# Attention row maxima: two heads' products in the array's row halves, one maximum over two banks

## What was changed

A maximum job covers both heads: two products with 64 rows of contraction each (rows 0 to 63 for head 0, rows 64 to 127 for head 1, the high parts alone), into two neighbouring banks, and one VectorE maximum over both. There are 30 such jobs a pair in place of 60. The slots have one or two in turn in place of three, and at most one job, or a v projection with the maximum behind it, stands ahead of the values; the second maximum stands behind them. A maximum of pairs 1 to 5 takes both banks of the ring of two. The eight banks are one tensor.

```diff
-    maxima_jobs = [("max", hd, t, *BLOCKS[g], g) for hd in range(2) for t in range(NT) for g in range(3)]
+    maxima_jobs = [("max", t, *BLOCKS[g], g) for t in range(NT) for g in range(3)]
     MAX_SLOTS = SLOTS - QK_JOBS - 4
     V_TILES = 2
-    V_AT = (1, 3, 5, 7, 9)
+    V_AT = (0, 4, 8, 10, 12)
+    assert len(maxima_jobs) * 2 == MAX_SLOTS * 3
     for n in range(MAX_SLOTS):
-        count = -(-len(maxima_jobs) // (MAX_SLOTS - n))
-        todo.append([maxima_jobs.pop(0) for _ in range(count)])
+        todo.append([maxima_jobs.pop(0) for _ in range(1 + n % 2)])
         if n in V_AT:
             todo[-1].insert(0, ("v", 2, V_AT.index(n)))
...
-    LEAD_BANKS = 8
+
+    banks_of, freed_by = [[] for _ in range(PAIRS)], [[] for _ in range(PAIRS)]
+    users, turn = {}, 0
+    for i in range(PAIRS):
+        for n, job in enumerate(jobs_of[i]):
+            count = 2 if job[0] == "max" else 1
+            ring = range(8) if i == 0 else range(6, 8)
+            at = turn % len(ring)
+            if at + count > len(ring):
+                turn, at = turn + 1, 0
+            banks = [ring[at + j] for j in range(count)]
+            turn += count
+            banks_of[i].append(banks)
+            freed_by[i].append(max((users[b] for b in banks if b in users), default=0))
+            users.update({b: i * JOBS + n + 1 for b in banks})
...
+        def both_banks(i, n, w):
+            first = banks_of[i][n][0] * 512
+            return s.banks[:, first:first + 1024].rearrange("p (h n) -> p h n", h=2)[:, :, 0:w]
...
-                    ins = dve.tensor_reduce(maxima[0:rows(t), hd * NT + t, g:g + 1], bank[0:rows(t), 0:w], AX.X, ALU.max)
+                    ins = dve.tensor_reduce(maxima[:, :, :].rearrange("p (h t) g -> p h t g", h=2)[0:rows(t), :, t, g],
+                                            both_banks(i, n, w)[0:rows(t), :, :], AX.X, ALU.max)
...
-                if i >= 1:
-
-                    pe.wait_ge(job_dve, i * JOBS + n - 1)
-                elif n >= LEAD_BANKS:
-
-                    pe.wait_ge(job_dve, n - LEAD_BANKS + 1)
+                if freed_by[i][n]:
+
+                    pe.wait_ge(job_dve, freed_by[i][n])
...
-                    ins = pe.matmul(bank[0:rows(t), 0:w], q1[:, i % 2, hd, t * P:t * P + rows(t)],
-                                    k1[:, i % 2, hd, at:at + w], start=True, stop=True)
+                    for hd in range(2):
+                        dims = slice(hd * HD, (hd + 1) * HD)
+                        ins = pe.matmul(both_banks(i, n, w)[0:rows(t), hd, :],
+                                        q1[dims, i % 2, hd, t * P:t * P + rows(t)], k1[dims, i % 2, hd, at:at + w],
+                                        start=True, stop=True)
...
-                for j in todo_now[0:2]:
+                ahead = 2 if len(todo_now) == 2 and later[todo_now[0]][0] != "max" else 1
+                for j in todo_now[0:ahead]:
                     job(i + 1, j)
                 if n >= 2:
                     values(n - 2)
-                for j in todo_now[2:]:
+                for j in todo_now[ahead:]:
                     job(i + 1, j)
```

More of the change, by code:

```diff
@@ L1785, in lead_maxima @@
     def lead_maxima(tiles, g):
-        return [("max", hd, t, g * 512, min(512, N - g * 512), g) for t in tiles for hd in range(2)]
+        return [("max", t, g * 512, min(512, N - g * 512), g) for t in tiles]
     lead = [("qk", 0, 0), ("qk", 1, 0), ("qk", 0, 1)] + lead_maxima(range(0, 4), 0)
@@ L1858, in job_bank @@
         def job_bank(i, n):
-            return s.ps[n % LEAD_BANKS] if i == 0 else s.ps[6 + (i * JOBS + n) % 2]
+            return s.ps[banks_of[i][n][0]]
+        def both_banks(i, n, w):
+            first = banks_of[i][n][0] * 512
+            return s.banks[:, first:first + 1024].rearrange("p (h n) -> p h n", h=2)[:, :, 0:w]
         def act_count(i, n):
@@ L2056, in job @@
                 elif kind == "max":
-                    hd, t, at, w, g = what
+                    t, at, w, g = what
                     dve.wait_ge(job_product, i * JOBS + n + 1)
-                    ins = dve.tensor_reduce(maxima[0:rows(t), hd * NT + t, g:g + 1], bank[0:rows(t), 0:w], AX.X, ALU.max)
+                    ins = dve.tensor_reduce(maxima[:, :, :].rearrange("p (h t) g -> p h t g", h=2)[0:rows(t), :, t, g],
+                                            both_banks(i, n, w)[0:rows(t), :, :], AX.X, ALU.max)
                 else:
@@ L2140, in job @@
                 elif kind == "max":
-                    hd, t, at, w, g = what
+                    t, at, w, g = what
                     if i == 0:
                         pe.wait_ge(job_dve, 1 + max(lead.index(("qk", 0, t // 4)), lead.index(("qk", 1, g))))
-                    elif n == QK_JOBS:
+                    elif t == 0 and g == 0:
                         pe.wait_ge(job_dve, i * JOBS + QK_JOBS)
-                    ins = pe.matmul(bank[0:rows(t), 0:w], q1[:, i % 2, hd, t * P:t * P + rows(t)],
-                                    k1[:, i % 2, hd, at:at + w], start=True, stop=True)
+                    for hd in range(2):
[3 more added lines that the diff above has]
+                                        start=True, stop=True)
                 else:
@@ L2832, in setup @@
 def setup(nc, s, scope):
-    s.ps = [scope.enter_context(nc.psum_tensor(f"bank{i}", [P, 512], F32)) for i in range(8)]
+    s.banks = scope.enter_context(nc.psum_tensor("bank", [P, 8 * 512], F32))
+    s.ps = [s.banks[:, i * 512:(i + 1) * 512] for i in range(8)]
     s.ident = sbuf(nc, scope, "ident", [P, P], F32)
```

## The computation

```python
qkv = (x @ Wqkv).reshape(B, T, 3, H, HD)          # T = 1250, H = 12, HD = 64
q, k, v = (qkv[:, :, 0], qkv[:, :, 1], qkv[:, :, 2])
scores = jnp.einsum('bqhd,bkhd->bhqk', q, k) * jnp.float32(HD) ** (-0.5)
attn = jax.nn.softmax(scores, axis=-1)            # the row maxima stabilise the exponential
out = jnp.einsum('bhqk,bkhd->bqhd', attn, v).reshape(B, T, D)
```

## Where the time went without the edit

| | value |
|---|---|
| median of three runs | 2191.75 us |
| profiled execution, own time | 2190.95 us |
| its span | 2189.2 us |
| jobs of pair 0, ahead of the slots | about 1120 to 1182 us of the span |
| slots with jobs beside them | about 1182 to 1700 us |
| last pair's slots, no jobs | about 1700 to 1754 us |
| TensorE busy from 1200 to 1700 us | 92.3 to 94.0 us of each 100 |
| VectorE busy there | 70.0 to 72.9 us of each 100 |
| ScalarE busy there | 62.1 to 65.2 us of each 100 |
| granted TensorE clock there | 0.98 to 1.00 |

### One profiled run, no edit

How to read it: one execution, slowest core, us unless ns; L and a number is a source line. 1 busy time by engine, 2 the same in 40 slices (tenths; PEclk the granted TensorE clock), 3 DMA queues, 4 the chain that set the end, 5 groups by cost and what they waited for, 6 DMA issues and landing times. The chain is left out here.

```text
span 2189.2 us, 31569 instructions
## 1 busy us (share of the span) xinstructions
PE 1761.3 (80%) x11538; PEld 986.8 (45%) x11539; DVE 1304.8 (60%) x2268; ACT 1113.9 (51%) x2007; POOL 646.0 (30%) x725
## 2 busy tenths in 40 slices
PE   4899952999997899579649898989899974348992
PEld 2455421555554466345325444445454442325661
DVE  8577557877774311386356768676857545636324
ACT  4888143877773200364414666666666912435430
POOL 6696000533341000042201424242424502420003
PEclk9799955999999899589779999999999987569996
DMA  3011000011001611031240000000000012178436
GB/s 120 34 39 40 1 0 22 12 34 34 32 32 62 209 40 34 1 107 44 95 134 23 23 1 23 1 22 1 8 1 1 1 44 80 45 270 284 156 110 232
DMA packets 78568, 134.26 MB, mean 61 GB/s; under 512 B 10598, under 2 KB 49766, under 8 KB 78416
## 3 DMA queue, kind: packets, MB, share of 16 engines
q1 hardware_dynamic: 72432, 105.84, 14.3%
q0 software_dynamic: 5984, 26.39, 3.6%
HBM read 85.37 MB, written 46.83 MB: 60 GB/s over the span
## 5 line engine op out<-in xcount | busy, mean ns | idle before, releaser
L1947 POOL TENSOR_TENSOR a_p_lo<-a_work,a_p_hi 128x416 f16<-128x416 f32 (+3 forms) x220 | 216.7, 1009 | 437.4 <-ACT a_p_hi L2013 437.4
L1140 POOL TENSOR_TENSOR x<-g_work,g_p_hi 128x416 f16<-128x416 f32 (+1 forms) x120 | 122.3, 1039 | 336.1 <-ACT g_p_hi L1134 335.3
L2059 DVE TENSOR_REDUCE a_maxima<-bank 128x1 f32<-128x418 f32 (+3 forms) x360 | 196.0, 586 | 28.4 <-PE bank L2148 25.5
L2004 ACT ACTIVATE a_work<-bank 128x416 f32<-128x416 f32 (+2 forms) x360 | 165.8, 513 | 51.6 <-PE bank L2170 50.6
L390 POOL TENSOR_SCALAR h_hi<-e_iota,e_table 125x128 f16<-125x128 f16 x240 | 157.6, 675 | 46.0 <-PE bank L590 26.3
L2013 ACT ACTIVATE a_p_hi<-a_work 128x832 f16<-128x832 f32 (+2 forms) x180 | 161.6, 898 | 5.2
L74 PE MATMUL bank<-g_p_hi,h_hi 128*128 128x416 f16 (+1 forms) x480 | 163.6, 341 | 0.0
L76 PE MATMUL bank<-g_p_hi,h_lo 128*128 128x416 f16 (+1 forms) x480 | 163.1, 340 | 0.0
L75 PE MATMUL bank<-x,h_hi 128*128 128x416 f16 (+1 forms) x480 | 163.1, 340 | 0.0
L2148 PE MATMUL bank<-a_k,a_q 128*128 128x418 f16 (+3 forms) x360 | 110.8, 354 | 54.8 <-DVE a_k L2047 27.4
L409 ACT ACTIVATE h_lo<-e_iota,e_table 125x241 f16<-125x241 f16 x320 | 126.9, 488 | 18.9 <-DVE e_table L468 18.9
(11 more groups left out here) (355 smaller groups left out, 4743.3 us busy)
## 6 DMA issues: line engine op xcount, KB each, us to landing
x_w<-in_L_ffn_W SPq DMA_DIRECT2D x48, 384.0 KB, 4.1
slot_rows<-a_stack SPq DMA_DIRECT2D x2, 5184.0 KB, 23.7
x_row<-slot_rows SPq DMA_DIRECT2D x27, 384.0 KB, 3.9
slot_out<-x_y SPq DMA_DIRECT2D x27, 384.0 KB, 2.4
x<-in_x SPq DMA_DIRECT2D x2, 3456.0 KB
qkv_w<-in_L_ffn_Wqkv SPq DMA_DIRECT2D x18, 384.0 KB, 3.4
p_w<-in_L_gnn_W SPq DMA_DIRECT2D x4, 1536.0 KB, 6.8
w<-in_L_gnn_W SPq DMA_DIRECT2D x16, 384.0 KB, 5.7
```

The costliest lines, as they stand in the source:

```text
L1947: ins = pool.tensor_tensor(p_lo[0:r, n % RING, hd, 0:w], work[0:r, n % RING, hd, 0:w], p_hi[0:r, n % RING, hd, 0:w], ALU.subtract)
L2004: ins = act.activation(work[0:r, n % RING, hd, 0:w], s.ps[2 * (n % 2) + hd][0:r, 0:w], ACT.Exp, scale=scale)
L2059: ins = dve.tensor_reduce(maxima[0:rows(t), hd * NT + t, g:g + 1], bank[0:rows(t), 0:w], AX.X, ALU.max)
```

## A guess before measuring

TensorE, busy over 92%, was taken to bound the slots with jobs. Terms -5.3 + 3 + 6 + 5.5 - 4 gave about +5.5 us a pair, +27 in five; less some 3 ahead, about +25: 2217 us, range 2182 to 2246.

## On the chip

The kernel now needs 2.2% more time.

The changed kernel takes 2241.47 us (median of four, 2240.4 to 2242.06) against 2193.03 us for the kernel before in four runs: ratio 1.0225, 95% interval 1.0211 to 1.0238. It is slower by 48.4 us. The profiled execution took 2241.77 us, its span is 2240.0 us, 50.8 us more than that of the kernel before.

The account below looks back on a forecast made before the run.

Parts of the forecast that it names:

- Row halves run two at a time and save 5.3 us a pair of heads: Maxima's products in the slots: 60 products become 30 pairs run together, 5.3 us less for each of five pairs of heads.
- A change of array shape costs about 0.10 us, 3 us a pair: Slots: maxima standing apart bring 30 more shape changes, about 0.10 us each, 3 us back a pair.
- Waiting behind each v projection, 1.1 us in 25 places: Behind v projections the maximum waits for both readers of its bank, 1.1 us five times a pair, 5.5 us.
- Waiting in the ring, 6 us a pair: Slots: holding both banks makes a 1.5 us cycle, some 0.6 us of waiting in each of ten slots, 6 us a pair.
- Of the waits there now, about 4 us a pair, most goes: Slots: TensorE's present waits for maxima, about 4 us a pair, mostly vanish; entered in the sum as -4.
- Ahead of the slots VectorE saves its fixed part, 0.13 us 30 times, some 3 us: Stretch ahead of the slots: VectorE saves about 0.13 us fixed part per merged maximum, 30 times, some 3 us.
- The strongest way to the other side: Slots: shape changes free, only waits behind v remain, -5.3 + 5.5 - 2 a pair, about 2180 us; faster given 0.18.

## Review

### Why the prediction had the side right and the size wrong

The forecast was 2217 us, 25 us slower, in a range up to 2246; it came out 48.4 us slower. The main cause of the measured outcome: a maximum over both heads holds both banks of a ring of two, so each job waits until the one before it has been read, 1.47 us from product to product, and behind a v projection 1.1 us with nothing in between. In the slots TensorE lost 57.3 us more at these places and saved 26.1 us of products. Two edits that take this away (values put behind each v projection, and maxima that read only half their columns, which leaves out half of their input) took the changed kernel from 2241.5 to 2171.7 us, below the 2191.5 us of the kernel before in the same runs. What the second edit shows is a shorter hold, not a kernel that could be used.

- **Row halves run two at a time and save 5.3 us a pair of heads: right.** The products' streaming fell from 52.1 to 26.0 us in five pairs. With full rows put back, the changed kernel took 2254.95 us, 13.5 us more.
- **A change of array shape costs about 0.10 us, 3 us a pair: right.** With the 64-row products alone in the kernel before, 175 places between scores and maxima cost 16.8 us, and the kernel took 9.3 us more. The Trainium skill, TensorEngine Tiling (Array Packing), Key Properties, says that changing the tiling mode drains the engine. The trace agrees in that it has a gap of 0.10 us at each such place.
- **Waiting behind each v projection, 1.1 us in 25 places: right.** It was 1.108 us each, 27.7 us. The Trainium skill, TensorEngine Tiling (Array Packing), PSUM Bottleneck, says that tiling speeds up TensorE and not the reading of its banks; the trace agrees, with 1.02 us of reading behind 0.28 us of products. The Trainium skill, Perfetto Trace Analysis, Optimizing Tensor Performance, advises that independent groups of products go round the banks, so that reading one overlaps the next. The trace agrees: with single banks the next product started 0.06 us behind the v projection, with both banks held 1.15 us behind it.
- **Waiting in the ring, 6 us a pair: the mechanism right.** The cycle was forecast as 1.5 us and is 1.47. The place left out was the v projection that waits for the last slot's maximum, 8.3 us in five pairs.
- **Of the waits there now, about 4 us a pair, most goes: wrong.** The long ones grew. At ten places in five pairs TensorE waits for a maximum that stands behind a reciprocal of 2.7 us on VectorE; they lost 15.9 us before and 27.1 us after, and still 20.3 us with the maxima reading half their columns. With the changes of shape, all losses at the maxima other than behind v came to +29.7 us against 25 forecast, so that smaller errors partly cancelled there.
- **Ahead of the slots VectorE saves its fixed part, 0.13 us 30 times, some 3 us: wrong, and the clearest miss.** The stretch became 7.0 us longer. The fixed part was read from mean durations (586 ns for 416 columns and 682 for 512 would give 0.17, and 30 times 0.13 is 3.9); back to back, VectorE took 4.88 us for eight maxima of 512 columns before and takes 4.62 us for four of 1024 now, a saving of 0.065 us a job. And TensorE ran slower: its mean granted clock was 0.73 in place of 0.87, and the unchanged products of the q, k and v projections took 5.4 us more from start to start. TensorE also waited 9.8 us for the maxima there in place of 2.0, but that weighs less: with full rows put back it waited 7.9 us, at a clock of 0.89, and the stretch took 48.8 us, 4.7 less. The 64-row products alone, in the kernel before, made the stretch only 0.5 us longer, so the loss needs them and the held banks together; why the clock falls then is not shown.
- **Not in the sum at all: the rest of the core's time at a lower clock.** In the stretch with jobs, 30.5 us passed at 1.2 GHz in place of 13.4 (mean clock 0.97 in place of 0.99). If TensorE streams all through such time it loses half of it, so by estimate up to 8.5 us more; 7.4 us more were lost inside v projections, scores and the other places away from the maxima. Behind the first 3 us of the slots all of this time came in seven pieces, each beginning within 2 us of the end of one of the ten waits behind a reciprocal; before there were three, at the same kind of wait. The 64-row form is not needed for it in the slots, as with full rows put back 42.0 us passed at 1.2 GHz; alone, in the kernel before, it went with 27.0 us. Behind attention, where no instruction was changed, the profiled execution took 5.0 us more, with 170.8 us at 1.2 GHz in place of 161.3. That this comes from the change is not shown: with other edits this stretch took 436.7 to 442.5 us.

In the profiled executions the sum was thus 38.6 us in the slots where 27 were forecast (the terms -5.3, 3, 6, 5.5 and -4 add up to 26 in five pairs), +7.0 where -3 was forecast, and +5.0 that nobody had forecast. The largest single error, 10 us, is that of the stretch ahead of the slots: a gain was booked for VectorE from isolated durations, with no look at what the wider jobs do to TensorE's order and clock. In the slots 7.4 us were missed away from the maxima and 4.7 at them.

The strongest way to the other side, in which changes of shape cost nothing and only the waits behind v remain, gives 2180 us and was not what happened. The kernel whose maxima read half their columns comes nearest to it: its waits behind v stay, most others go, and it took 2202.07 us, as its changes of shape did cost 0.10 us each and the ten waits behind reciprocals stayed. With values behind each v projection as well it took 2171.69.

### What to carry to other kernels

Count the banks that a job holds against the ring that it turns in: when a job takes the whole ring, the distance from one job to the next is product, reading and both signals in a row, here 1.47 us, and every gap in the order shorter than that becomes idle time of the busiest engine. A merged reading instruction saves little when its parts already ran back to back (0.065 us a job here), and it hands back its first bank only at its end. And one wait in front of another can hide its worth: moving the maximum away from the v projection brought 7.3 us in the slots while the ring was slow, and 27.9 us once it was quick. Last, look at what else stands in the queue of the engine that frees the banks: a reciprocal of 2.7 us in front of ten maxima made 27.1 us of the waiting.

### What the runs showed of the hardware

Two products in row halves into two banks started at most 6 ns apart and ran together: three such pairs of 512 columns in a row (1151.33 us ahead of the slots) started 0.22 us apart, as single products of 512 columns do, and with the change of shape taken off a pair of 416 columns cost about 0.174 us, as products in column halves do. A change between a full array, row halves and column halves cost 0.10 us in every direction seen. One VectorE maximum over two banks took 1.02 us for 832 columns, and reading 416 of them, 208 in each bank, about 0.59 us.

Unexpected was the clock. In the stretch ahead of the slots, where TensorE's products come in bursts between waits, the mean granted clock was 0.87 with full rows and single banks, 0.79 with row halves and single banks, 0.73 with row halves and both banks, and 0.89 with full rows and both banks. The change of form alone, in the kernel before (0.79), left the length of that stretch nearly as it was (46.9 against 46.4 us), with 19.6 us at 1.2 GHz in place of 12.3. How the clock is granted was not tried further.
